# Weights first, then x: reordering the start of a linear-attention and expert kernel on one Trainium2 core

## The diff under test

Nothing is computed differently; instructions are moved, two waits are added and some are dropped.

- On ACT's queue `W_out` goes ahead of `W_qkv`, and the bias column gets a semaphore of its own, `d_bcol`. SP issues the first piece of x and then waits for `d_w` 48 (router weights, W_out, W_qkv landed) before it issues the second piece; `bias_bc` goes behind the second piece.
- PE's wait before the first fold is for `c_pool` 5 (the identity), `d_w` 48 and `c_center` 1 (the centring matrix, now DVE's second instruction). The product with the bias column goes behind W_v times W_out, with a wait for `d_bcol`; the wait for all of DVE's constants goes to `m_of(0)`.
- DVE takes the moments of batch 0 behind four short instructions, and most constants behind them; the offsets of batch 0 come between the constants.
- In step 0 PE does K ahead of Q.
- Batch 1 gets a layer-norm group of its own, and the tables `STATS`, `OFFSETS`, `LOGS`, `AHEAD` change so that fewer batches' moments are taken in step 0 and more in step 1.
- The zeros stored behind `expert_results` are counted by `d_tail`, which SP waits for (32) ahead of the first expert loads; the later wait for them is dropped.

```diff
-    GROUPS = (0, 1, 4, 7, 10, 13, 16)
+    GROUPS = (0, 1, 2, 4, 7, 10, 13, 16)
 @block.sync
                 sp.dma_start(xs[:, some, 0:D], x_t[:, some, :]).then_inc(d_x[c], 16)
                 if c == 0:
+                    sp.wait_ge(d_w, 48)
+                if c == 1:
                     sp.dma_start(bias_bc[:, 0:D], ...).then_inc(d_bias, 16)
...
-            sp.dma_start(y2[K * NTOK:, :]..., zeros...).then_inc(d_empty, 16)
+            sp.dma_start(y2[K * NTOK:, :]..., zeros...).then_inc(d_tail, 16)
...
-                sp.wait_ge(d_empty, 16)
...
-            sp.wait_ge(d_tail, 16)
+            sp.wait_ge(d_tail, 32)
 @block.scalar
             act.dma_start(rw_sb[:, :], router_w).then_inc(d_w, 16)
+            act.dma_start(wout_sb[:, :], w_out).then_inc(d_w, 16)
             act.dma_start(wqkv_sb[:, :, :], ...).then_inc(d_w, 16)
-            act.dma_start(wout_sb[:, :], w_out).then_inc(d_w, 16)
-            act.dma_start(bias_col[:, :], ...).then_inc(d_w, 16)
+            act.dma_start(bias_col[:, :], ...).then_inc(d_bcol, 16)
...
-            LOGS = {(0, "cT"): 1, (1, "rs2"): 2, (5, "v"): 3, (6, "ln2"): 4, (7, "ln2"): 5}
-            AHEAD = {(0, "lx"): 1, (0, "ms"): 2, (2, "lx"): 3, (2, "xf"): 4, (3, "rs2"): 5, ...
+            LOGS = {(0, "cT"): 1, (1, "rs2"): 2, (2, "rs2"): 3, (5, "v"): 4, (6, "ln2"): 5, (7, "ln2"): 6}
+            AHEAD = {(0, "lx"): 1, (1, "ms"): 2, (2, "lx"): 3, (3, "lx"): 4, (3, "rs2"): 5, ...
...
-            nc.scalar.activation(bias_bc[:, D:], banks[6][:, 2 * E:3 * E], ACT.Copy).then_inc(c_wc, 1)
             xnT_copy(0)
             act.wait_ge(c_w, 3)
             nc.scalar.activation(wall[:, 2 * D:2 * D + DE], banks[5][:, 0:DE], ACT.Copy).then_inc(c_wc, 1)
+            act.wait_ge(c_w, 4)
+            nc.scalar.activation(bias_bc[:, D:], banks[6][:, 2 * E:3 * E], ACT.Copy).then_inc(c_wc, 1)
 @block.vector
-            STATS = {(0, "den"): (1, 2), (0, "x1"): (3,), (0, "s1"): (4,), (1, "den"): (5,), (1, "x1"): (6,), (1, "st2"): (7,), (1, "ix"): (8,),
-                     (3, "den"): (9,), (3, "s1"): (10,), (4, "den"): (11,), (4, "slots"): (12,), ...
-            OFFSETS = {(0, "q"): 1, (1, "xb"): 2, (5, "ix"): 3, (8, "ix"): 4, (8, "sel"): 5}
+            STATS = {(0, "den"): (1,), (0, "x1"): (2,), (1, "st2"): (3,), (1, "ix"): (4,), (1, "s1"): (5, 6), (2, "slots"): (7,),
+                     (3, "den"): (8,), (3, "s1"): (9,), (4, "den"): (10,), (4, "slots"): (11,), (5, "den"): (12,), ...
+            OFFSETS = {(0, "x1"): 1, (1, "xb"): 2, (2, "sel"): 3, (5, "ix"): 4, (8, "ix"): 5, (8, "sel"): 6}
+            dve.wait_ge(c_pool, 5)
+            nc.vector.tensor_scalar(center[:, :], ident[:, :], -1.0 / D, None, ALU.add).then_inc(c_center, 1)
...
+            nc.vector.memset(ones_bf[:, :], 1.0).then_inc(c_dve, 1)
...
             first_moments(0)
+            dve.wait_ge(c_pool, 12)
+            nc.vector.tensor_copy(before[:, :], tri_f[:, :]).then_inc(c_dve, 1)
...
             first_offsets(0)
+            nc.vector.tensor_copy(xf[:, :, TOKEN], tok_i[:, :]).then_inc(c_dve, 1)
...
 @block.tensor
-            pe.wait_ge(c_pool, 12)
-            pe.wait_ge(d_w, 64)
-            pe.wait_ge(c_dve, 15 + len(SOON))
+            pe.wait_ge(c_pool, 5)
+            pe.wait_ge(d_w, 48)
+            pe.wait_ge(c_center, 1)
...
-            mm(banks[6][:, 2 * E:3 * E], bias_col[:, 0:1].to_broadcast([P, P]), ...).then_inc(c_w, 1)
...
             mm(banks[5][:, 0:DE], wqkv_sb[:, 2, :], woT[:, :], start=True, stop=True).then_inc(c_w, 1)
+            pe.wait_ge(d_bcol, 16)
+            mm(banks[6][:, 2 * E:3 * E], bias_col[:, 0:1].to_broadcast([P, P]), ...).then_inc(c_w, 1)
...
             def m_of(q):
+                if q == 0:
+                    pe.wait_ge(c_dve, 15 + len(SOON))
...
-                at(q_of, s)
+                if s > 0:
+                    at(q_of, s)
                 at(rank_of, s - 2)
                 at(o_of, s - 1)
                 at(k_of, s)
+                if s == 0:
+                    at(q_of, s)
                 at(v_of, s)
```

More of the change, by code:

```diff
@@ L188, in linear_attention_moe @@
         yg = sb("yg", [P, NT, K, D])
[L190 removed]
+        d_w, d_bcol, d_bias, d_ew = sem("d_w"), sem("d_bcol"), sem("d_bias"), sem("d_ew")
         d_x = [sem(f"d_x{i}") for i in range(4)]
[L192 removed]
+        c_pool, c_dve, c_center, c_tail = sem("c_pool"), sem("c_dve"), sem("c_center"), sem("c_tail")
         c_w, c_wc = sem("c_w"), sem("c_wc")
@@ L206, in linear_attention_moe @@
         b_landed = sem("b_landed")
-        d_yg = [sem(f"d_yg{g}") for g in range(NB)]
+        d_yg = [sem(f"d_yg{g}") for g in range(NB - 1)]
         f_sum, f_out = sem("f_sum"), sem("f_out")
-        d_empty = sem("d_empty")
         d_out, d_out_soon = sem("d_out"), sem("d_out_soon")
@@ L298, in _ @@
             sp.wait_ge(c_pool, 1)
-            sp.dma_start(y2[K * NTOK:, :].rearrange("(a p) d -> p a d", p=P), zeros[:, :].unsqueeze(1).to_broadcast([P, TB * K, D])).then_inc(d_empty, 16)
+            sp.dma_start(y2[K * NTOK:, :].rearrange("(a p) d -> p a d", p=P), zeros[:, :].unsqueeze(1).to_broadcast([P, TB * K, D])).then_inc(d_tail, 16)
             sp.wait_ge(c_tail, 3)
@@ L596, in _ @@
             nc.vector.memset(ln_eps[:, :], LN_EPS).then_inc(c_dve, 1)
[L597 to L616, removed]
             def first_moments(q):
@@ L637, in add_bias @@
                     dve.wait_ge(d_bias, 16)
-                    dve.wait_ge(c_wc, 5)
+                    dve.wait_ge(c_wc, 6)
                 dve.wait_ge(S["lx"], q + 1)
@@ L760, in in_between @@
                     first_offsets(OFFSETS[s, after])
-            first_moments(0)
-            first_offsets(0)
+            dve.wait_ge(c_pool, 5)
+            nc.vector.tensor_scalar(center[:, :], ident[:, :], -1.0 / D, None, ALU.add).then_inc(c_center, 1)
+            nc.vector.memset(ones_bf[:, :], 1.0).then_inc(c_dve, 1)
+            nc.vector.memset(vsb[:, :, :, 0], 1.0).then_inc(c_dve, 1)
+            nc.vector.memset(seen[:, 0, :, :], 0.0).then_inc(c_dve, 1)
+            first_moments(0)
+            dve.wait_ge(c_pool, 12)
+            nc.vector.tensor_copy(before[:, :], tri_f[:, :]).then_inc(c_dve, 1)
+            nc.vector.tensor_copy(iota_e[:, :], iota_i[:, :]).then_inc(c_dve, 1)
+            nc.vector.tensor_copy(base_bf[:, :, :], base_i[:, :, :]).then_inc(c_dve, 1)
+            nc.vector.tensor_copy(base_e[:, :], base_i[:, 0, :]).then_inc(c_dve, 1)
+            first_offsets(0)
+            nc.vector.tensor_copy(xf[:, :, TOKEN], tok_i[:, :]).then_inc(c_dve, 1)
+            nc.vector.tensor_copy(place1[:, :], part_i[:, :]).then_inc(c_dve, 1)
+            nc.vector.tensor_scalar(step_f[:, :], step_i[:, :], float(BLK - 1), None, ALU.add).then_inc(c_dve, 1)
+            nc.vector.tensor_copy(rowc[:, 0:NL], rowc_i[:, :]).then_inc(c_dve, 1)
+            nc.vector.memset(ew_sb[:, E, :], 0.0).then_inc(c_dve, 1)
+            nc.vector.memset(ones_l[:, :], 1.0).then_inc(c_dve, 1)
+            for turn, some in SOON.items():
+                nc.vector.memset(limit[:, some[0]:some[-1] + 1], float(U * (turn + 1) - E)).then_inc(c_dve, 1)
+            dve.wait_ge(c_dve, 14 + len(SOON))
+            nc.vector.tensor_tensor(pick[:, :, :], iota_e[:, 0:NB].unsqueeze(1).to_broadcast([P, NB, NB]),
+                                    iota_e[:, 0:NB].unsqueeze(2).to_broadcast([P, NB, NB]), ALU.is_equal).then_inc(c_dve, 1)
             for s in STEPS:
@@ L1050, in _ @@
             pe.wait_ge(c_wc, 1)
-            mm(banks[6][:, E:2 * E], wout_sb[:, :], wall[:, 3 * D + E:], start=True, stop=True)
-            mm(banks[6][:, 2 * E:3 * E], bias_col[:, 0:1].to_broadcast([P, P]), wall[:, 3 * D + E:], start=True, stop=True).then_inc(c_w, 1)
+            mm(banks[6][:, E:2 * E], wout_sb[:, :], wall[:, 3 * D + E:], start=True, stop=True).then_inc(c_w, 1)
             def transposes(bank, src, name):
@@ L1066, in k_of @@
                     pe.wait_ge(c_wc, 3)
+                    pe.wait_ge(S["cT"], q + 1)
                 need(pe, S["k"], q)
@@ L1073, in v_of @@
                 if q == 0:
-                    pe.wait_ge(c_wc, 6)
+                    pe.wait_ge(c_wc, 5)
                 need(pe, S["v"], q)
@@ L1123, in _ @@
             mm(banks[5][:, 0:DE], wqkv_sb[:, 2, :], woT[:, :], start=True, stop=True).then_inc(c_w, 1)
+            pe.wait_ge(d_bcol, 16)
+            mm(banks[6][:, 2 * E:3 * E], bias_col[:, 0:1].to_broadcast([P, P]), wall[:, 3 * D + E:], start=True, stop=True).then_inc(c_w, 1)
             for s in STEPS:
```

9 lines of the change are left out of this document (4 added, 5 removed).

## The program it belongs to

```python
x = x + attn(layernorm(x))        # linear attention with relu, per batch
x = x + ffn(layernorm(x))         # 16 experts, every token goes to 2 of them

def attn(h):                      # per batch b
    q, k, v = split(h @ W_qkv.T)              # 3 x [N, 128]
    q, k = relu(q) + 1e-6, relu(k) + 1e-6
    kv = k.T @ v                              # [128, 128]
    z = 1 / (q @ k.sum(tokens) + 1e-6)
    return ((q @ kv) * z) @ W_out.T + b_out

def ffn(h):                       # router_w [128, 16]
    w, idx = top_k(softmax(h @ router_w), 2)
    # tokens over an expert's capacity get weight 0
    return sum over the two experts of w * ((silu(h @ gate_w[e]) * (h @ up_w[e])) @ down_w[e])
```

## Where the time went without the edit

| | before |
|---|---|
| median of 3 runs | 263.82 us (263.49 to 264.31) |
| the profiled execution | 263.7 us, its span 261.1 us |
| granted TensorE clock, mean over the span | 0.789 of full speed |
| PE busy | 161.3 us (62%) |
| DVE busy | 151.9 us (58%) |
| ACT busy | 97.1 us (37%) |
| POOL busy | 138.2 us (53%) |

### One profiled run, no edit

How to read it: one execution, slowest core, us unless ns; L and a number is a source line. 1 busy time by engine, 2 the same in 40 slices (tenths; PEclk the granted TensorE clock), 3 DMA queues, 4 the chain that set the end, 5 groups by cost and what they waited for, 6 DMA issues and landing times.

```text
span 261.1 us, 4314 instructions
## 1 busy us (share of the span) xinstructions
PE 161.3 (62%) x979; PEld 137.5 (53%) x979; DVE 151.9 (58%) x746; ACT 97.1 (37%) x313; POOL 138.2 (53%) x154
## 2 busy tenths in 40 slices
PE   6397648559569549563588497648649586484000
PEld 5276536447457428452587486638548485373000
DVE  5459946936827817587084274737536447447463
ACT  2277436556455336345034133334234134133000
POOL 3001745736746735657556576656856675557400
PEclk9569968977956965975779869988977959869655
DMA  4997101111111122111324254234533646321863
GB/s 115 308 291 194 54 31 42 51 33 41 47 37 41 51 75 73 41 41 51 74 62 109 65 130 114 77 109 149 151 97 88 218 106 189 100 73 31 240 207 99
DMA packets 33144, 26.79 MB, mean 103 GB/s; under 512 B 4668, under 2 KB 29505, under 8 KB 33120
## 3 DMA queue, kind: packets, MB, share of 16 engines
q1 hardware_dynamic: 24944, 16.35, 23.8%
q0 software_dynamic: 4352, 8.47, 9.5%
q10 hardware_dynamic: 3824, 1.71, 2.3%
HBM read 14.57 MB, written 12.47 MB: 104 GB/s over the span
## 4 chain that ended last, share of the span: by engine, by line
PE 30%; issue 24%; ACT 11%; DVE 10%; another core or an unknown queue 10%; SPq 5%; PEld 4%; PEldq 2%; DMA 2%; DVEq 0%; POOL 0%; ACTq 0%; POOLq 0%
PE bank L1197 7%; PE bank L1099 4%; PE bank L1209 4%; PE bank L1078 3%; PEld bank L1197 2%; ACT xn L460 2%; PE bank L1091 2%; PE bank L1180 2%; PE bank L1084 2%; PE bank L1069 2%; PE bank L1042 2%; SPq L311 1%; DMA yg<-expert_results 1%; ACT vsb L453 1%
## 5 line engine op out<-in xcount | busy, mean ns | idle before, releaser
L424 POOL DMA_INDIRECT expert_results<-ye,dst x72 | 72.3, 1004 | 45.1 <-ACT ye L567 27.0
L410 POOL DMA_INDIRECT expert_rows<-xf,slots x64 | 63.3, 989 | 61.5 <-DVE slots L730 35.4
L874 DVE TENSOR_TENSOR hT<-sg,bank 128x256 f32<-128x256 f32 x36 | 15.1, 418 | 52.7 <-ACT sg L556 34.1
L1197 PE MATMUL bank<-xeT,ew 128*128 128x128 f32 x224 | 36.7, 316 | 8.6 <-issue 3.6
L1197 PEld LDWEIGHTS bank<-xeT,ew 128*128 128x128 f32 x224 | 33.3, 228 | 11.5 <-issue 6.9
L556 ACT ACTIVATE sg<-bank 128x256 f32<-128x256 f32 x36 | 13.9, 387 | 45.6 <-PE bank L1197 24.9
L1091 PE MATMUL bank<-vsb,ksb 128*128 128x145 f32 x64 | 15.1, 369 | 22.8 <-issue 13.9
L1209 PE MATMUL bank<-ew,hT 128*128 128x128 f32 x112 | 20.5, 311 | 13.6 <-DVE hT L874 8.6
L1091 PEld LDWEIGHTS bank<-vsb,ksb 128*128 128x128 f32 x64 | 11.3, 238 | 27.2 <-issue 16.0
L1209 PEld LDWEIGHTS bank<-ew,hT 128*128 128x128 f32 x112 | 17.1, 218 | 15.3 <-DVE hT L874 9.5
L567 ACT ACTIVATE ye<-bank 128x256 f32<-128x256 f32 x36 | 13.8, 386 | 22.8 <-PE bank L1209 14.4
(11 more groups left out here) (164 smaller groups left out, 311.1 us busy)
## 6 DMA issues: line engine op xcount, KB each, us to landing
xe<-expert_rows SPq DMA_DIRECT2D x72, 65.0 KB
yg<-expert_results SPq DMA_DIRECT2D x16, 256.0 KB, 3.4
xs<-in_L_attn_x_dram SPq DMA_DIRECT2D x2, 768.0 KB, 10.1
out_dram<-yg ACTq DMA_DIRECT2D x11, 128.0 KB, 1.9
expert_results<-ye,dst POOLq DMA_INDIRECT x72
expert_rows<-tailrows SPq DMA_DIRECT2D x17, 65.0 KB, 4.7
expert_rows<-xf,slots POOLq DMA_INDIRECT x64
out_dram<-yg SPq DMA_DIRECT2D x5, 128.0 KB
```

The costliest lines, as they stand in the source:

```text
L410: nc.gpsimd.indirect_dma_start(out=xbuf, out_offset=bass.IndirectOffsetOnAxis(ap=slots[:, col:col + 1], axis=0), in_=xf[:, t, :], in_offse ...
L424: nc.gpsimd.indirect_dma_start(out=y2, out_offset=bass.IndirectOffsetOnAxis(ap=dst[:, v:v + 1], axis=0), in_=ye[:, v, :], in_offset=None, ...
L874: nc.vector.tensor_tensor(hT[:, p % 2, :], sg[:, p % 2, :], banks[2 + p % 2][:, 2 * P:4 * P], ALU.mult).then_inc(B["hT"], 1)
L1197: ins = mm(banks[2 + p % 2][:, (2 * c + u) * P:(2 * c + u + 1) * P], weights_of(i, 2 * p + u)[:, c * D:(c + 1) * D], xeT[:, p % 2, u * P:( ...
```

## A guess before measuring

PE's 5.46 us wait for the bias column, then half clock, was taken to bound the start. 5.3 - 0.4 - 1.0 - 0.3 = 3.6 us off 263.7 gives 260.1, as median 260.2; range 257.6 to 264.0.

## On the chip

The kernel now needs 1.5% less time.

In one job the changed kernel took 262.79 us (median of 18 runs, 259.31 to 266.62) and the kernel before 265.85 (18 runs, 262.87 to 274.23). The ratio is 0.9853, 95% interval 0.9808 to 0.9897: 1.5% of 263.8 us, 3.9 us, where 3.6 were forecast. The profiled execution took 260.07 us, span 258.3, mean granted clock 0.775. Ratios here leave out disturbed executions (the profiled ones of e6 and e8 among them, of which only the first 17 us are read), so they can differ from the ratio of the two medians. In two later jobs the same two kernels gave 1.0007 (0.9956 to 1.0058) and 0.9772 (0.9664 to 0.988). The medians of all runs say 0.988, 0.992 and 0.988. So two jobs of three put the changed kernel ahead and one tells no difference: the sign is likely, and the size lies between nothing and 2.3%. The prediction's 0.3% for what can be told from no change was too fine.

What follows compares the result with a forecast made beforehand.

Steps and rivals of the forecast that it cites:

- Weights: Start: W_qkv lands at 4.7 us (4.3 to 7.6), so PE starts folding 5.4 us earlier, at about 5.0.
- Second piece of x: Load issued by SP at 4.75 us instead of 1.78; takes 3.65 us to land (3.3 to 7.2).
- L: Moment the second piece of x has landed: 8.4 us, between 7.6 and 14.8.
- From L to M of batch 1: Chain behind the second piece of x: 7.73 us, so M of batch 1 starts at 16.1, 5.3 us earlier.
- Third piece: DVE's wait for x ahead of batch 4's moments: 0.3 us lost, between 0 and 2.1.
- Clock: PE may fall to half clock in batch 1's step while x is awaited: 0.4 us lost, between 0 and 1.0.
- Moments later: Moments of batch 7 moved to step 2 (0.68 us) and batch 12 to step 5 (0.3): together 1.0 lost, 0 to 1.4.
- Step lengths as before, and what is won moves everything behind it: Behind M of batch 1: steps keep their lengths, the gain shifts scatters and expert loop too, except for the priced losses.
- Rival 1: Second piece of x still takes 7.2 us; only 0.3 us won, 263.5 us, no change; chance 0.12.
- rival 3: PE still waits for the bias column, 8.1 us, ahead of batch 0; 1.0 us won, 262.8 us; chance 0.10.
- Rival 2: Third piece of x takes 11.0 us and DVE waits until 16.75; slower, 265.2 us; chance 0.11.
- Rival 4: Irregular waits in the chain come by time, not place; up to 3.1 us either way, 257.1 to 263.3; chance 0.09.

Runs made afterwards that it cites:

- e6: Changed kernel with the normalized batch 4 written one place earlier in ACT's program (step 2, not step 3); ratio to the kernel before 0.9818.
- e8: Changed kernel with x cut 1, 3, 3 and 9 batches instead of 1, 3, 6 and 6, halving the third piece; ratio to the kernel before 0.9846.
- e9: The changed kernel unaltered, timed again in another job; 268.82 us against 271.0 for the kernel before, ratio 1.0007.
- e5: Changed kernel with 11 multiplications of zeros on PE (4 behind V of batch 0, 7 behind V of batch 1); ratio to the kernel before 0.9862.
- e12: The changed kernel unaltered, timed a third time; 268.07 us against 271.37 for the kernel before, ratio 0.9772.
- e7: Changed kernel with the edits of e4 and e6 and 9 multiplications of zeros (5 and 4) in steps 0 and 1; ratio to the kernel before 0.9798.
- e4: Changed kernel with the bias row on ACT's queue behind the bias column, instead of SP's queue; ratio to the kernel before 0.981.
- e10: Changed kernel with the edits of e4 and e6, without zeros; 264.4 us, ratio to the kernel before 0.9843.
- e11: As e10, with multiplications of zeros in steps 0 to 3 (5, 4, 4, 4); 267.37 us, ratio to the kernel before 0.9911.
- e2: Kernel before with the loads' part alone (ACT's queue order, SP's wait, bias column's own semaphore, its product moved); ratio to the kernel before 1.0028.
- e3: Changed kernel with the loads of before, so only the new order of work and tables; ratio to the kernel before 0.9972.
- e1: Changed kernel without SP's wait for the weights (d_w 48); 269.28 us against 270.4 for the kernel before, ratio 0.9918.

## Review

### Why the prediction was right, point by point

- **Weights: right.** Landed at 4.64 (forecast 4.7), PE folding at 5.48 (5.0) with full clock, K of batch 0 at 7.68 (7.5).
- **Second piece of x: right, a little dear.** 3.2 us to landing (3.65), DVE at 7.92 (L = 8.4). By the Trainium skill ("DMA: Bandwidth & Descriptors", "Anatomy of one DMA — SWDGE (gpsimd) path"), whose figures are for DMAs issued by GpSimd while SP issued this one, it would be 2.9, an estimate from that page; the measured 3.2 lies between it and my term.
- **From L to M of batch 1: right in sum.** K's copy at L + 1.78 (2.0). M of batch 1 at L + 8.76; less the wait of 1.74 that is 7.02, where 7.73 was forecast.
- **Third piece: the step that was mis-sized.** 1.74 us of wait for 0.3, near the dear end (2.1). In the same kernel's second profile (e9) the wait is 2.18, and in e5 2.34, past that end. It was named as a sign of a wrong prediction (over 1 us), and the sign came. The term took the bias row at little more than its bytes. With the row between, the whole third piece landed at 12.5 to 13.0 (changed kernel, e9, e12, e5); with the row moved, at 10.6 to 11.0 (e7, e4, e10, e11); half the size is worth 0.8 (e8). M of batch 1 came out right (16.68; 16.84 by the forecast's terms, 21.44 less 5.3 - 0.4 - 0.3) because L was 0.5 early, the chain behind it 0.7 shorter and the clock term nil, which together make up for 1.4 more of waiting: the sum is right by luck.
- **Clock: right in kind, in the wrong step.** No loss in step 1 (O 0.76 us), where 0.4 stood; half clock in steps 2 and 3 (O 1.29), of which e5 puts 0.6 us on the path in step 2 and 0.1 in step 3. The term's own sum is a little off: 2.5 us in the ratio of 1.75 is 4.4, not 4.6. Whether the clock falls in step 1 varies: in e4 it did and cost 1.3 us, more than the term's upper bound of 1.0; in e10, with the same program there, it didn't.
- **Moments later: right where it could be told.** 0.7 us in step 2 (0.68).
- **Step lengths as before, and what is won moves everything behind it: wrong.** The lead falls from 4.76 to 2.4 by batch 3, about 1 us of it in step 3, comes back to 4.9 at batch 4, is 0.3 at the first expert product and ends at 2.8 in the span. Of the prediction's chain from the start to the end only the start is shown.
- **Rival 1 (x keeps 7.2 us)** is out by the row of 3.2, **rival 3 (the column)** by 2.5. **Rival 2 (the third piece)** has its mechanism, not its price: 1.74 us in the changed kernel, and all of the gain in e2, where the old tables stand. **Rival 4** was right that the irregular waits are worth some 3 us, wrong that they come by time: the long steps keep their place, and their size varies.

Had only e9's job been measured, the answer would have been "no change", though the start of that kernel was as forecast: there the prediction's last sign of being wrong came, M of batch 1 over 4 us earlier and the end not. The forecast of the start rests on the traces. That of the end, 260.2 us against 3.9 below before, was lucky in the job it was compared with, and in the waits behind batch 1.

### What to carry to other kernels

Where small loads that everything needs share the DMA engines with bulk data, hold the bulk back until they have landed, and in the same edit take out of the first step all work that needs the later bulk: here neither half alone gave anything that could be told (e2, e3), and all but the wait won 1.6 of the 4.8 us at M of batch 1 (e1). Look at what stands in a queue ahead of the next needed piece, however few its bytes (e4, e7). And follow a lead won at the start through to the end, with the same instruction in both traces: where waits of unknown cause as large as the gain lie on its way, one job doesn't settle the size.

### What the runs showed of the hardware that was not expected

- A 64 KB copy of one row to all partitions took 5.0 to 5.7 us behind a 384 KB piece (changed kernel, e5) and 3.6 to 4.0 us on the other queue (e7, e11), while 192 KB of weights took 2.8. The 768 KB piece issued behind it landed after 6.9 us (changed kernel) and 7.6 (e5), one of 384 KB in its place after 6.8 (e8).
- A load of 0.5 KB, 4 bytes per partition, took 2.3 to 2.5 us while the large pieces of x were held back, and 7.9 to 8.9 us beside it (e3, e1).
- ACT waited 4.21 and 7.57 us for V of batch 4 in two executions of the same kernel (changed, e9), and 2.64 in a third (e12), where waits of 1.05 and 1.77 us lie just before it.
- The same program, M of batch 0 at 11.23 and 11.24, had a granted clock of 0.55 in one execution (e4, 12.4 to 16.2) and of 1.00 in another (e10, 12.4 to 19.3).
